# Expert layer: first-layer weights of a tile by DRAM transfer from ScalarE's queue in place of a VectorE copy on chip

## The diff under test

A tile's first weights are no longer copied by VectorE out of a table on chip, and the 2 MB table is neither loaded nor kept. ScalarE issues a 256 KB transfer from DRAM into the same four buffers: four at the start of the stage, and then, after the GELUs of tile i, that of tile i+4. VectorE casts the list of experts to integers once for this and signals the inputs after the scaling. TensorE's hidden waits for the transfer as well. The last round of ScalarE's loop stands by itself.

```diff
--- before.py
+++ after.py
@@ -157,7 +157,6 @@
         wr = sb("wr", [C, E])
         brb = sb("brb", [P, E])
         lngbT = sb("lngbT", [C, 2 * E])
-        w1 = sb("w1", [C, E, F])
         w2 = sb("w2", [P, E, FK, C])
         b1T = sb("b1T", [P, FK, E])
         b2b = sb("b2b", [P, E, C])
@@ -257,6 +256,7 @@
         firstrow = sb("firstrow", [1, MOE_TILES], I32)
         tex = sb("tex", [1, 1 + MOE_TILES + 2])
         texi = sb("texi", [1, 3], I32)
+        tei = sb("tei", [1, MOE_TILES], I32)
         ydig = sb("ydig", [1, ROUNDS, UNROLL])
         doneff = sb("doneff", [1, ROUNDS])
         doneby = sb("doneby", [1, ROUNDS], I32)
@@ -380,7 +380,6 @@
                      for b in range(B) for k in range(2)]:
                     sp.dma_start(dst, src).then_inc(sem("vectors_loaded"), 16)
             sp.dma_start(b2b[:, :, :], a["L1_ffn_b2"].unsqueeze(0).broadcast_to([P, E, C])).then_inc(sem("b2_loaded"), 16)
-            sp.dma_start(w1[:, :, :], a["L1_ffn_W1"].rearrange("e d f -> d e f")).then_inc(sem("w1_loaded"), 16)
             for e in range(E):
                 sp.dma_start(w2[:, e, :, :], a["L1_ffn_W2"][e].rearrange("(k p) d -> p k d", p=P)
                              ).then_inc(sem("w2_loaded"), 16)
@@ -694,7 +693,12 @@
             for t in range(T + 4):
                 step(t)
 
-            def gelu(r, u):
+            def weights(i, u):
+                e = act.value_load(tei[0:1, bass.ds(i, 1)], min_val=0, max_val=E - 1)
+                act.dma_start(w1f[u % WBUFS][:, :], a["L1_ffn_W1"][bass.ds(e, 1)].rearrange("e d f -> d (e f)")
+                              ).then_inc(sem(f"weights_loaded{u}"), 16)
+
+            def gelu(r, u, more):
                 i = UNROLL * r + u
                 act.wait_ge(sem("bias1_ready"), i + 1)
                 if not (isinstance(r, int) and r == 0 and u < 2):
@@ -706,12 +710,19 @@
                     nc.scalar.activation(hidT[u % 2][:, k, :], bank[:, ROWS * (k % 2):ROWS * (k % 2 + 1)], ACT.Gelu,
                                          bias=b1f[:, u % WBUFS, k:k + 1]
                                          ).then_inc(sem("gelu_done" if k == FK - 1 else "gelu_part"), 1)
-
+                if more or u < UNROLL - WBUFS:
+                    weights(i + WBUFS, (u + WBUFS) % UNROLL)
+
+            act.wait_ge(sem("experts_listed"), 1)
+            for u in range(WBUFS):
+                weights(u, u)
             for u in range(UNROLL):
-                gelu(0, u)
-            with act.Fori(1, ROUNDS) as r:
+                gelu(0, u, True)
+            with act.Fori(1, ROUNDS - 1) as r:
                 for u in range(UNROLL):
-                    gelu(r, u)
+                    gelu(r, u, True)
+            for u in range(UNROLL):
+                gelu(ROUNDS - 1, u, False)
             for t in range(T):
                 act.wait_ge(sem("sum_done"), t + 1)
                 act.dma_start(out_d[:, t * P:(t + 1) * P, :].rearrange("b p c -> p b c"),
@@ -1056,6 +1067,7 @@
             def hidden(r, u):
                 i = UNROLL * r + u
                 pe.wait_ge(sem("inputs_ready"), i + 1)
+                pe.wait_ge(sem(f"weights_loaded{u}"), 16 * (r + 1))
                 if not (isinstance(r, int) and r == 0 and u < 2):
                     pe.wait_ge(sem("gelu_done"), i - 1)
                 for k in range(FK):
@@ -1561,6 +1573,7 @@
             chain(v.tensor_tensor(past[:, :, :], bc(tend[:, :], 1, MOE_TILES), tile_i, ALU.is_le))
             chain(v.tensor_reduce(tef[:, :], past[:, :, :], AX.X, ALU.add))
             chain(v.tensor_scalar(tex[:, 1:1 + MOE_TILES], tef[:, :], float(E - 1), None, ALU.min))
+            v.tensor_copy(tei[:, :], tex[:, 1:1 + MOE_TILES]).then_inc(sem("experts_listed"), 1)
             chain(v.tensor_copy(texi[:, 0:2], tex[:, 1:3]))
             chain(v.tensor_copy(texi[:, 2:3], tex[:, MOE_TILES:MOE_TILES + 1]))
 
@@ -1581,9 +1594,7 @@
 
                 dve.wait_ge(sem("rows_turned"), i + 1)
                 v.tensor_scalar(xeT[:, u % WBUFS, :], pG[u % 2][:, 0:ROWS], lngbT[:, bass.ds(e, 1)],
-                                lngbT[:, bass.ds(e + E, 1)], ALU.mult, ALU.add).then_inc(sem("rows_scaled"), 1)
-                v.tensor_copy(w1f[u % WBUFS][:, :], w1[:, bass.ds(e, 1), :].rearrange("p e f -> p (e f)")
-                              ).then_inc(sem("inputs_ready"), 1)
+                                lngbT[:, bass.ds(e + E, 1)], ALU.mult, ALU.add).then_inc(sem("inputs_ready"), 1)
 
                 v.tensor_copy(b1f[:, u % WBUFS, :], b1T[:, :, bass.ds(e, 1)].rearrange("p k e -> p (k e)")
                               ).then_inc(sem("bias1_ready"), 1)
@@ -1630,7 +1641,6 @@
             chain(v.tensor_reduce(doneff[:, :], ydig[:, :, :], AX.X, ALU.add))
             v.tensor_copy(doneby[:, :], doneff[:, :]).then_inc(sem("experts_packed"), 1)
             dve.wait_ge(sem("experts_packed"), 1)
-            dve.wait_ge(sem("w1_loaded"), 16)
             dve.wait_ge(sem("b2_loaded"), 16)
             for u in range(2):
                 inputs(0, u, dve.value_load(texi[0:1, u:u + 1], min_val=0, max_val=E - 1))
```

## The computation

```python
def _L1_ffn_ref(x, Wr, br, ln_g, ln_b, W1, b1, W2, b2):      # W1 (8,128,512), W2 (8,512,128)
    xt = x.reshape(N, D)
    probs = jax.nn.softmax(xt @ Wr + br, axis=-1)
    top_p, top_idx = jax.lax.top_k(probs, TOP_K)
    weights = top_p / top_p.sum(axis=-1, keepdims=True)
    ...
    xe = xn[None, :, :] * ln_g[:, None, :] + ln_b[:, None, :]
    h = jax.nn.gelu(jnp.einsum('end,edh->enh', xe, W1) + b1[:, None, :], approximate=False)
    y = jnp.einsum('enh,ehd->end', h, W2) + b2[:, None, :]
    y_tok = jnp.transpose(y, (1, 0, 2))
    sel = jnp.take_along_axis(y_tok, top_idx[:, :, None], axis=1)
    out = (weights[:, :, None] * sel).sum(axis=1)
```

## Baseline

| | before |
|---|---|
| time, median of 3 (lowest to highest) | 717.01 us (716.50 to 717.72) |
| span of the profiled execution (its own device time isn't listed apart) | 714.7 us |
| busy share: TensorE, VectorE, ScalarE, GpSimd | 76%, 63%, 46%, 38% |
| 600 to 640 us: TensorE, VectorE, ScalarE, GpSimd busy | 39.49, 28.73, 22.88, 19.84 of 40 us |
| the same: granted clock, DMA share, GB/s | 1.00, 0.23, 66 |
| rows of a tile, 65 KB: issue to landing, median | 1.8 us |
| rows scattered from a tile: issue to landing, median | 2.2 to 2.3 us |

### Its profile

The page is one execution under the profiler, slowest core; times in us unless marked ns, Lnnn a source line. Parts: engine busy times, 40 slices in busy tenths (PEclk is TensorE's granted clock), DMA queues, the critical chain, the costliest instruction groups (busy, mean ns, idle before and its releaser), DMA issues.

```text
span 714.7 us, 13292 instructions
## 1 busy us (share of the span) xinstructions
PE 543.3 (76%) x3706; PEld 446.0 (62%) x3739; DVE 453.0 (63%) x1449; ACT 327.9 (46%) x861; POOL 272.4 (38%) x274
## 2 busy tenths in 40 slices
PE   5768987987978977888979889543105999999960
PEld 3456756756747856657748668332105999999960
DVE  7426463754746758948967875755673667766746
ACT  4164534444543554653652653535213555555530
POOL 7201131231231332731741745463561544445440
PEclk9576887977988999988987986765556999999985
DMA  7800000000000000100000100000021222222219
GB/s 160 253 2 1 1 0 1 1 0 1 1 1 0 1 1 1 31 1 0 27 5 1 32 1 27 4 30 16 30 68 45 64 63 68 61 66 63 66 35 342
DMA packets 34576, 28.13 MB, mean 39 GB/s; under 512 B 6823, under 2 KB 30265, under 8 KB 34528
## 3 DMA queue, kind: packets, MB, share of 16 engines
q1 hardware_dynamic: 24288, 16.45, 8.2%
q0 software_dynamic: 4352, 8.47, 3.6%
q10 hardware_dynamic: 5888, 2.62, 1.3%
HBM read 16.36 MB, written 11.67 MB: 39 GB/s over the span
## 4 chain that ended last, share of the span: by engine, by line
PE 47%; DVE 17%; ACT 9%; issue 8%; POOL 6%; DMA 6%; another core or an unknown queue 3%; DVEq 1%; SPq 1%; POOLq 0%; ACTq 0%
PE pO L873 6%; PE pO L1076 5%; PE pS L853 5%; PE pG L783 5%; PE pG L883 3%; POOL expert_rows L1758 3%; PE pS L1063 3%; DVE cacc L1192 3%; PE pA L1063 3%; DVE x_tok L1356 2%; PE pG L813 2%; DVE PT L1251 2%; PE pG L793 2%; PE pO L864 2%
## 5 line engine op out<-in xcount | busy, mean ns | idle before, releaser
L873 PEld LDWEIGHTS pO<-vext,PT 128*128 128x128 f32 x512 | 75.0, 223 | 6.5 <-DVE PT L1251 3.0
L1758 POOL DMA_INDIRECT expert_rows<-xrow,slot x64 | 65.8, 1029 | 33.3 <-issue 16.2
L873 PE MATMUL pO<-vext,PT 128*128 128x33 f32 x512 | 76.1, 298 | 2.5 <-DVE PT L1251 1.8
L1750 POOL TENSOR_TENSOR var<-var,mhalf 128x16 f32<-128x16 f32 x16 | 49.4, 3090 | 61.0 <-DVE var L1283 61.0
L541 ACT ACTIVATE D<-pA 128x512 f32<-128x512 f32 x64 | 37.9, 594 | 69.2 <-remote 35.7
L853 PE MATMUL pS<-qT,xact 32*128 32x128 f32 x512 | 43.2, 315 | 30.3 <-DVE PT L1251 30.1
L1750 POOL TENSOR_TENSOR rs<-rs,mhalf 128x4 f32<-128x4 f32 x16 | 16.4, 1022 | 129.6 <-DVE rs L1369 85.1
L853 PEld LDWEIGHTS pS<-qT,xact 32*128 32x128 f32 x512 | 36.3, 213 | 45.7 <-DVE PT L1251 38.5
L706 ACT ACTIVATE sz<-pA,b1f 128x128 f32<-128x128 f32 x144 | 41.2, 369 | 30.9 <-PE pA L1063 30.9
L706 ACT ACTIVATE sx<-pS,b1f 128x128 f32<-128x128 f32 x144 | 41.2, 369 | 29.2 <-PE pS L1063 29.2
L1251 DVE TENSOR_TENSOR PT<-pS,D 128x512 f32<-128x512 f32 x64 | 43.9, 686 | 15.1 <-PE pS L853 9.8
(11 more groups left out here) (323 smaller groups left out, 1371.9 us busy)
## 6 DMA issues: line engine op xcount, KB each, us to landing
vs<-expert_rows SPq DMA_DIRECT2D x36, 65.0 KB, 1.8
vext<-expert_rows SPq DMA_DIRECT2D x36, 65.0 KB, 1.8
x_tok<-in_x SPq DMA_DIRECT2D x8, 256.0 KB, 6.2
w<-in_L_ffn_W SPq DMA_DIRECT2D x1, 2048.0 KB, 10.3
w<-in_L_ffn_W SPq DMA_DIRECT2D x8, 256.0 KB, 7.0
xT<-expert_out SPq DMA_DIRECT2D x4, 512.0 KB, 5.2
out<-x_tok ACTq DMA_DIRECT2D x8, 256.0 KB, 6.1
expert_rows<-xrow,slot POOLq DMA_INDIRECT x64, 2.4
```

The lines of the kernel that those rows point to most:

```text
L873: last = mm(pO[b // 2][:, o:o + DE], PT[:, h % 2, b, :], vext2[t % 2][:, b, h, :], start=False, stop=(h % HPH == HPH - 1), skip_group_chec ...
L1750: g.tensor_tensor(ap, ap, mhalf[:, 0:n], ALU.pow).then_inc(sem(done), 1)
L1758: g.indirect_dma_start(xs, bass.IndirectOffsetOnAxis(slot[:, k, b:b + 1].bitcast(U32), 0), xrow[:, b, k, :], None).then_inc(sem(f"scattere ...
```

## A guess before measuring

The prediction took TensorE to set the expert loop's pace; -3 us for the copy's waits and +1 us for the added traffic gave -2 us, 715.0 us, with a range of 711.5 to 723.0 us.

## On the chip

Slower: a run takes 2.3% more time than it did.

The changed kernel takes 735.0 us (729.96 to 737.14, 4 runs), the kernel before 716.94 us (716.50 to 717.72, 4 runs). The ratio is 1.0226 with a 95% interval of 1.0178 to 1.0275: slower by some 18 us, outside the range of the prediction and on its other side.

The account below looks back on a forecast made before the run.

Parts of the forecast that it names:

- +1 us for the traffic: Expert loop's DMA path: 256 KB more per 1.9 us tile lengthens row loads and result stores, put at +1 us.
- TensorE sets the pace: Expert loop: TensorE bounds the tiles, with GELU groups 1.90 us apart and TensorE busy 39.49 of 40 us.
- -3 us for the copy: TensorE's turn of new rows: nearly all eleven waits for VectorE's weight copy should go, about -3 us.
- The strongest rival: ScalarE's issue overlaps its GELUs by only 0.3 us, +5 us, or not at all, +27 us; slower overall 0.32.
- the sum: Total of -2 us, assuming ScalarE's issue overlaps its GELUs by 0.4 us or more, needing at most about 1.87 us.
- No delay at the start: Stage start: the first four transfers begin some 10 us before the first rows are read, so no delay expected.

## Looking back

### Why the prediction was wrong

The prediction was 715.0 us, within 711.5 to 723.0, and the change made it 735.0 us, ratio 1.0226. Point by point:

**The main cause.** The 256 KB of weights that are now transferred per tile lengthen the other transfers of the expert stage: row loads from 1.8 to 2.4 and 2.5 us in the median, scattered stores from about 2.25 to about 3.1 us. Eight row buffers make these two a part of a loop of five tiles (turn, hidden, result, store of the result of tile j-3, load of the rows of tile j+5 into its buffer, turn). Five tiles last 9.46 us at TensorE's pace; one round of the loop after the change took 11.05 us in the chain, and TensorE's waits for rows rose from 1.7 to 14.5 us, in a stage that grew by 15.0 us, from 148.5 to 163.6 us. The other 3.9 us by which the profiled execution was later lie ahead of the stage and aren't explained by it. Shown by runs: with the transfers cut to 64 KB at the same number of issues the kernel took 721.4 us (ratio to before on that chip 1.0015, 0.9973 to 1.0058); with the copy put back and the transfers landing where nothing reads them it took 737.9 us (1.0263); with the loops written out, 16 row buffers and all the bytes it took 711.2 us, where the same kernel with 8 took 742.1 us.

**The step that failed: +1 us for the traffic.** The prediction had seen the place (it said that the added traffic lengthens the row loads and the stores, and that their path has little slack) and then put +1 us on it, without working it out. It was +15 us in the stage. Two things were left undone. It didn't follow the path until it closed: then it is seen to be a loop, whose excess over TensorE's pace is paid again each time round, 72 / 5 = 14 times, and not once. And it put no number on the slack: by an estimate some 0.5 us a round (9.46 us less 8.9 us, which is the traced round of 11.05 us with the landings of before put in). Two landings with 0.86 and 1.31 us more than before, as the traced round has them, exceed that by 1.6 us, and 14 x 1.6 = 22 us is an estimate for the case that every round had landings so long. With the medians of 545 to 690 us (loads 1.8 to 2.5 and 2.8 us, stores 2.2 and 2.3 to 2.9 and 3.2 us) the excess is about 1.1 us and the estimate about 15 us, as was measured; that it comes so close is in part luck, as the slack isn't the same in every round.

**"TensorE sets the pace" held only in part.** The kernel before with its loops written out and 16 row buffers took 710.82 us, ratio 0.9917 (0.9880 to 0.9953), with a stage 7.3 us shorter. TensorE was busy for 39.49 of 40 us before, yet did 345 matmuls in them, against 361 with 16 buffers. So the loop already cost the kernel before some 7 us, and longer landings added to that.

**The -3 us for the copy.** The prediction expected nearly all of TensorE's waits for VectorE's copy to go: eleven of them, 3.7 us in all. They went, and yet with the copy taken out of the kernel before, and nothing in its place, the time was 717.28 us, ratio 0.9983 (0.9940 to 1.0025), and the stage of the profiled execution 0.9 us shorter. So in the stage the term had about a third of its size, and no gain in the time is shown. With 16 row buffers and the copy left in, TensorE didn't wait for the copy once from 560 to 680 us: in this trace the copy is no limit where the loop of stores and row loads is open. How these waits follow from the loop wasn't traced step by step.

**The strongest rival was the wrong one.** The prediction feared most that ScalarE's issue of a transfer wouldn't overlap with its GELUs, so that ScalarE set the period. The overlap came as the sum assumed: the issue stands 0.07 us behind the end of the GELUs and is through 0.30 us before the next GELU can start, and ScalarE's idle time stayed 0.75 us, with TensorE ahead of it. ScalarE's sequencer did run ahead of its engine, as the prediction had read of VectorE's.

**No delay at the start.** The first four weight transfers are issued between 532.93 and 536.3 us, and the first rows are turned at 546.07 us, 10 us after. The prediction expected these transfers not to delay the start. In the changed kernel's trace the first turn came 3.9 us later than before, but the chain ahead of it was already 3.6 us later at 525.21 us, before any of these transfers was issued. Over eight kernels the first turn lies between 540.49 and 547.66 us, the latest two in the kernels with loops written out and 256 KB transfers; what moves it wasn't tried.

The Trainium skill, page "DMA: Bandwidth & Descriptors", section "Queues, rings and completion order", says that each DMA engine serves the queues that it has work for in turn, packet by packet. By that a row load shares its engines with a weight transfer under way, which the traces agree with: row loads landed after 1.8, 2.5 and 3.4 us at DMA shares of 0.23, 0.63 and 0.74. Whether it is this turn-taking, or a slower answer of the memory, that makes them longer isn't told apart by these runs.

### What to carry to other kernels

Before adding traffic to a stage that is bound by an engine, follow the buffers round: from a buffer's last reader through the store and the next load back to the engine, count the tiles that one round spans, and compare its time with so many tiles of the engine's pace. If what is left is less than the landings will grow by, the excess is paid once each round; here that was so with the DMA engines busy for 0.63 of the time. A further set of buffers cures it with all the bytes in place: 16 row buffers made the changed kernel as fast as the one before with 16 (711.15 and 710.82 us), and were worth 0.8% (ratio 0.9917) to the kernel that had no added traffic. An engine that is busy for 39.49 of 40 us isn't a sign that no such loop holds it up: count its instructions as well.

### What the runs showed of the hardware that was not expected

- Landings grow long before the transfers fill the DMA engines. A 65 KB load of rows took 1.8 us in the median at a DMA share of 0.23, about 2.5 us at 0.63 and 3.4 us at 0.74 (66, 176 and 209 GB/s moved from 600 to 640 us), and a scattered store 2.2 to 2.3, then 2.9 to 3.2, then 3.6 us. The bandwidth went on rising meanwhile: 176 GB/s with 8 row buffers, 209 GB/s with 16.
- ScalarE can issue a transfer from a run-time address between two groups of GELUs at no visible cost to them: it is 0.75 us idle between them, and SyncE takes 1.13 us for such an issue, but the issue on ScalarE was through 0.30 us before the next GELU could start. Its register loads ran during the GELUs before it.
- Code written out for 9 rounds was no faster than the loop: 742.07 us against 735.0 us on another chip (ratios to before 1.0293, 1.0215 to 1.0371, and 1.0226, 1.0178 to 1.0275).
